# elu + 1 of the keys from two ScalarE reads of PSUM and a GpSimd addition; the late attention products spread over the first pair's units

### Which function is being tuned?

```python
xn = layernorm(x)
# graph attention
z  = einsum('ni,hif->nhf', xn, W)             # 4 heads x 256
el = einsum('nhf,hf->nh', z, a_l)
er = einsum('nhf,hf->nh', z, a_r)
e  = leaky_relu(el[src] + er[dst], 0.2)
alpha = softmax of e over the edges of one dst
gat = segment_sum(alpha * z[src], dst)
# linear attention
q, k, v = split(xn @ w_qkv)
k = elu(k) + 1.0                              # q likewise
kv, k_sum = einsum('bnhd,bnhf->bhdf', k, v), k.sum(axis=1)
attn = (q @ kv) / (q @ k_sum + 1e-6)
x = x + gat + attn @ w_o
# then x = x + ternary_ffn(layernorm(x))
```

### Which lines change?

The keys' `elu + 1` is rewritten as `relu(k) + exp(-relu(-k))`. ScalarE reads each bank of PSUM twice, once for `relu(k)` and once for `relu(-k)`, and frees the bank after the second read; it then takes the exponential, with no wait for VectorE. GpSimd adds the two parts, ahead of its third group of four low parts in each iteration. VectorE's `phi_min` and `phi_end` are gone. The products for `el` and `er` of the second head pair (`z_dots` of pair 1), 20 in all, are computed two to a unit of the first iteration, between `probs` and `add_gat`. `z_low(1, ...)`, five subtractions, moves from after `probs(0, 1)` to the start of the second iteration, ahead of the wait for `el_free`. The tile that takes the unused products lies in another place.

```diff
@@ gpsimd
-            with pool.Fori(1 + ZU // QUAD, EARLY // QUAD) as q:
-                lo_quad(q)
+            with pool.Fori(0, 2) as j:
+                for i in range(2 * KT // QUAD):
+                    if i == KT // QUAD:
+                        for nt in range(NT):
+                            pool.wait_ge(k_pos, j * NT + (nt + 1))
+                            pool.wait_ge(k_exp, j * NT + (nt + 1))
+                            pool.tensor_tensor(k_sb[:, nt, :], tmp[:, nt, :], k_sb[:, nt, :], ALU.add).then_inc(k_ready, 1)
+                    lo_quad(j * (2 * KT // QUAD) + (1 + ZU // QUAD + i))
@@ scalar, copy_k and exp_k
-                    act.activation(tmp[:, nt, :], ps[:P, nt, :], ACT.Copy).then_inc(bank_free, 1)
+                    act.activation(tmp[:, nt, :], ps[:P, nt, :], ACT.Relu).then_inc(k_pos, 1)
+                    act.activation(k_sb[:, nt, :], ps[:P, nt, :], ACT.Relu, scale=-1.0).then_inc(bank_free, 1)
...
-                    act.wait_ge(k_min, j * NT + (nt + 1))
-                    act.activation(k_sb[:, nt, :], k_sb[:, nt, :], ACT.Exp).then_inc(k_exp, 1)
+                    act.wait_ge(bank_free, (j * 2 + Z_CH) * NT + (nt + 1))
+                    act.activation(k_sb[:, nt, :], k_sb[:, nt, :], ACT.Exp, scale=-1.0).then_inc(k_exp, 1)
@@ vector
-            def z_dots(c, nt):
+            def z_dots(c, nt, heads=(0, 1)):
...
-                for a in range(2):
+                for a in heads:
...
-            def phi_min(j, nt):
-                dve.wait_ge(bank_free, (j * 2 + Z_CH) * NT + (nt + 1))
-                dve.tensor_scalar(k_sb[:, nt, :], tmp[:, nt, :], 0.0, None, ALU.min).then_inc(k_min, 1)
-
-            def phi_end(j, nt):
-                dve.wait_ge(k_exp, j * NT + (nt + 1))
-                dve.scalar_tensor_tensor(k_sb[:, nt, :], tmp[:, nt, :], 1.0, k_sb[:, nt, :],
-                                         ALU.add, ALU.max).then_inc(k_ready, 1)
...
             for j in range(2):
+                if j == 1:
+                    for nt in range(NT):
+                        z_low(1, nt)
                 dve.wait_ge(up, 1)
                 dve.wait_ge(el_free, j * 2 + 2)
                 scores(0, j)
                 scores(1, j)
                 probs(0, j)
-                if j == 1:
-                    for nt in range(NT):
-                        z_low(1, nt)
+                if j == 0:
+                    dve.wait_ge(alr_late_in, 2 * 16)
                 for u in range(UPS):
-                    if u == PHI_UNIT:
-                        for nt in range(NT):
-                            phi_min(j, nt)
                     take(u, j)
                     if u + 2 < UPS:
                         scores(u + 2, j)
                     if u + 1 < UPS:
                         probs(u + 1, j)
-                    if PHI_UNIT <= u < PHI_UNIT + NT:
-                        phi_end(j, u - PHI_UNIT)
+                    if j == 0:
+                        z_dots(1, u // 2, [u % 2])
                     add_gat(u, j)
 
                 if j == 0:
-                    dve.wait_ge(alr_late_in, 2 * 16)
-                    for nt in range(NT):
-                        z_dots(1, nt)
                     dve.wait_ge(el, Z_CH * NT * ELS + 1)
                     diagonals(1)
```

More of the change, by code:

```diff
@@ L142, in gps_layer @@
         quant_rows = at("quant_rows", [P, 2, D], bf16, AREA)
-        junk = [at("junk", [P, ELS, F], f32, AREA + 30720 + 5 * 5376), at("junk_late", [P, ELS, F], f32, GAT + 5024)]
+        junk = [at("junk", [P, ELS, F], f32, AREA + 30720 + 5 * 5376), at("junk_late", [P, ELS, F], f32, FRAW)]
         centred = at("centred", [P, NT, D], f32, RAW)
@@ L212, in gps_layer @@
         rs = sem("rs")
-        k_min, k_exp, k_ready = sem("k_min"), sem("k_exp"), sem("k_ready")
+        k_pos, k_exp, k_ready = sem("k_pos"), sem("k_exp"), sem("k_ready")
         q_done, q_min, q_exp, q_ready = sem("q_done"), sem("q_min"), sem("q_exp"), sem("q_ready")
@@ L233, in gps_layer @@
         UNIT_STEPS = [5, 6, 7, 9, 10, 11, 12, 13, 14, 15]
-        PHI_UNIT = UNIT_STEPS.index(KT + 1)
         EL_STEP = 1
```

### What did one profiled run look like?

The page is one execution under the profiler, slowest core; times in us unless marked ns, Lnnn a source line. Parts: engine busy times, 40 slices in busy tenths (PEclk is TensorE's granted clock), DMA queues, the critical chain, the costliest instruction groups (busy, mean ns, idle before and its releaser), DMA issues.

```text
span 435.1 us, 7346 instructions
## 1 busy us (share of the span) xinstructions
PE 407.6 (94%) x2498; PEld 347.1 (80%) x2498; DVE 334.8 (77%) x871; ACT 180.3 (41%) x315; POOL 109.4 (25%) x96
## 2 busy tenths in 40 slices
PE   2589999999999998997999999999999999999997
PEld 1377777797888787876888777999999888888664
DVE  7889999979658799585877998356889567657783
ACT  2664464227446643623356443434443121221361
POOL 3500000000522232121323121266695002222020
PEclk9999999999999999998999999999999999999999
DMA  7924662311221211101211101346655200000034
GB/s 200 261 82 127 195 183 78 99 50 35 70 76 34 65 30 44 50 31 43 72 48 48 49 26 46 96 121 211 217 167 184 71 2 1 2 0 2 0 94 144
DMA packets 19747, 36.47 MB, mean 84 GB/s; under 512 B 2632, under 2 KB 3132, under 8 KB 19718
## 3 DMA queue, kind: packets, MB, share of 16 engines
q1 hardware_dynamic: 17442, 32.05, 25.6%
q10 hardware_dynamic: 2276, 4.05, 3.2%
HBM read 33.54 MB, written 2.56 MB: 83 GB/s over the span
## 4 chain that ended last, share of the span: by engine, by line
PE 72%; DVE 15%; DMA 5%; ACT 4%; issue 2%; SPq 1%; ACTq 0%; DVEq 0%
PE ps L1231 19%; PE ps L1232 18%; PE ps L1233 18%; PE ps L1537 4%; DVE prob L985 3%; DMA x_sb<-in_x 3%; DMA f_raw<-in_ffn_weights 2%; PE ps L1349 2%; PE ps L1424 2%; DVE junk_late L880 2%; PE ps L1370 2%; DVE k_sb L953 2%; DVE pt_lo L993 2%; DVE exp_a L983 2%; DVE score L964 1%
## 5 line engine op out<-in xcount | busy, mean ns | idle before, releaser
L349 POOL TENSOR_TENSOR w_lo<-w_raw,w_hi 128x512 fp32r<-128x512 f32 x36 | 50.6, 1411 | 222.0 <-ACT w_hi L390 222.0
L1231 PE MATMUL ps<-w_hi,act_hi 128*125 128x512 f32 x240 | 98.6, 411 | 1.0 <-ACT counts L493 0.7
L1232 PE MATMUL ps<-w_lo,act_hi 128*125 128x512 f32 x240 | 95.7, 399 | 0.0
L1233 PE MATMUL ps<-w_hi,act_lo 128*125 128x512 f32 x240 | 95.5, 398 | 0.0
L390 ACT ACTIVATE w_hi<-w_raw 128x512 fp32r<-128x512 f32 x52 | 32.7, 632 | 57.7 <-PE ps L1233 56.3
L1231 PEld LDWEIGHTS ps<-w_hi,act_hi 128*125 128x125 f32 x240 | 45.4, 189 | 11.3 <-issue 1.2
L1233 PEld LDWEIGHTS ps<-w_hi,act_lo 128*125 128x125 f32 x240 | 45.0, 188 | 11.7
L1232 PEld LDWEIGHTS ps<-w_lo,act_hi 128*125 128x125 f32 x240 | 45.2, 188 | 9.8
L1231 PE MATMUL ps<-act_hi,w_hi 128*128 128x312 f32 (+1 forms) x128 | 39.7, 310 | 0.0
L1232 PE MATMUL ps<-act_lo,w_hi 128*128 128x312 f32 (+1 forms) x128 | 39.1, 306 | 0.0
L1233 PE MATMUL ps<-act_hi,w_lo 128*128 128x312 f32 (+1 forms) x128 | 39.1, 306 | 0.0
(11 more groups left out here) (201 smaller groups left out, 850.9 us busy)
## 6 DMA issues: line engine op xcount, KB each, us to landing
w_raw<-in_weights SPq DMA_DIRECT2D x80, 256.0 KB, 2.8
f_raw<-in_ffn_weights SPq DMA_DIRECT2D x18, 256.0 KB, 3.4
f_raw<-in_ffn_weights ACTq DMA_DIRECT2D x14, 256.0 KB, 2.9
x_sb<-in_x SPq DMA_DIRECT2D x5, 448.0 KB
out<-x_sb SPq DMA_DIRECT2D x9, 224.0 KB
alr_first<-in_a_lr SPq DMA_DIRECT2D x1, 448.0 KB
bias_sb<-in_bias SPq DMA_DIRECT2D x1, 448.0 KB
x_sb<-in_x SPq DMA_DIRECT2D x5, 52.0 KB
```

The costliest lines, as they stand in the source:

```text
L349: pool.tensor_tensor(w_lo[:, s, :], w_raw[:, s, :], w_hi[:, s, :].bitcast(f32), ALU.subtract).then_inc(w_ready, 1)
L1231: pe.matmul(dst, a[0], b[0], start=first, stop=False)
L1232: pe.matmul(dst, a[0], b[1], start=False, stop=False)
L1233: return pe.matmul(dst, a[1], b[0], start=False, stop=last)
```

### How long did it take before?

| | |
|---|---|
| median of 3 runs | 435.91 us |
| span of the profiled execution | 435.1 us |
| PE busy | 407.6 us (94%) |
| DVE busy | 334.8 us (77%) |
| ACT busy | 180.3 us (41%) |
| POOL busy | 109.4 us (25%) |
| PE, share of the chain that ended last | 72% |
| DVE, share of that chain | 15% |
| the loop (`j` = 0 and 1), from the span's start | about 101 to 280 us |
| transposes (L1370) of two successive units without a wait, start to start | 5.80 us (173.97 to 179.77) |
| the transposes of one unit that DVE held up | 6.97 us after those before (141.95 to 148.92) |
| copy of one key tile from PSUM by ACT (L509) | 2.54 us for five |
| exponentials of the five key tiles (L515) | 2.72 us |

### What was expected?

TensorE was taken to set the time through both iterations, except where VectorE holds it up. The terms -4.7 (boundary), -0.8 (second iteration) and +3.8 (first iteration) summed to -1.7 us, so 434.2 us, range 430.8 to 437.8 us.

### Faster or slower?

Run time went up by 1.1%.

The changed kernel takes 440.32 us (median of six runs, 439.41 to 441.64) against 435.87 us for the kernel before in the same comparison. The ratio is 1.0109, 95% interval 1.0081 to 1.0137: slower by about 1.1%.

A forecast was written before the change was run, and what follows sets the result against it.

The forecast's parts named there:

- Between the iterations: Boundary of the two iterations: moving VectorE's twenty products removes a 2.9 us wait and slow work behind it, gaining 4.7 us.
- The wait at the additions: One unit's scores and probabilities, delayed by GpSimd's five back-to-back additions: a 2 to 3 us wait replacing three shorter ones.
- the case that the prediction named for the other side: Additions and two delayed subtractions hit score, maximum, probability; TensorE idles over 3 us per iteration, clock falls: 438.5 us; slower, chance 0.21.
- The clock behind it: TensorE's clock falling after over 3 us idle in each iteration, as at the boundary; claimed only in the 438.5 us case.
- The second iteration: Second iteration: VectorE loses its key work, one wait at the additions replaces three shorter ones; gain about 0.8 us.
- The first iteration: First iteration: two products in all ten units, VectorE 6.4 us a unit against TensorE's 5.8; loss of 3.8 us.
- ScalarE's doubled reads: Second iteration: with five more reads, ScalarE delivers its exponentials about 1 us later, just when GpSimd runs its five additions.

### Why was the prediction wrong?

The prediction was 434.2 us, range 430.8 to 437.8 us, from three terms: 4.7 us won between the two iterations of the loop, 0.8 us won in the second, 3.8 us lost in the first. Measured were 440.32 us, slower by 1.1%. A unit is in what follows the attention work of one head and one tile, ten to an iteration; a wait is one of TensorE before a unit's transposes.

The main cause of the slower time is that GpSimd's ten additions of the keys' two parts and VectorE's operations on two SBUF tiles exclude each other: one unit in each iteration kept TensorE waiting 4.9 us. Without the additions the kernel took 431.95 us against 434.95 us before, 0.8% faster; its loop was 8.8 us shorter than the changed kernel's. With operations of the same size on one tile in their place, which occupy GpSimd as long, it was equally short. The Trainium skill, in SBUF — State Buffer, section Who interferes with whom, states that a VectorE instruction with two SBUF inputs contends with a GpSimd instruction that reads SBUF. By the same page's section SBUF: two separate sides, the one that starts first has the shared ports for its whole instruction and the other fully blocks. The traces agree for a GpSimd operation with two inputs (VectorE's 0.16 us operation took 1.18 us); against GpSimd operations with one input, which read SBUF too, VectorE lost 0.2 to 0.4 us on three operations and nothing on the others, and there the measurement decides. The Trainium skill warns in Perfetto Trace Analysis, section Optimizing Scalar/DVE Operations, that moving work between these two engines might not help. The runs agree: here the keys' part of the change alone cost 2.1%.

**Between the iterations: right.** The prediction took away a 2.9 us wait and the slow products and matmuls behind it, 4.7 us in all. From the last unit's transposes of one iteration to the first of the next TensorE took 28.09 us where it had taken 32.82: 4.7 us.

**The wait at the additions: the step that failed.** The prediction said that the additions would collide with "the scores and probabilities of one unit, a wait of 2 to 3 us in place of three shorter ones", and made of it a gain of 0.8 us in the second iteration. The wait was 4.9 us in each iteration, and the second iteration lost 3.3 us. The prediction counted only the operations on whole tiles. VectorE's chain for one unit has six operations with two SBUF operands, three of them on 125x1, and five of the six were held. The score, the maximum and the probabilities took 0.48, 1.07 and 0.94 us longer than alone, 2.5 us together, which is the 2 to 3 us forecast. Two of the small ones took 0.72 and 1.02 us longer, 1.7 us that the prediction put at nothing. The rest is 0.6 us by which the keys' new ScalarE work made the unit later: 2.5 + 1.7 + 0.6 is 4.8 of the 4.9 us. This is the case that the prediction named for the other side, with the two small operations added: the additions collide with one operation after the other, TensorE idles over 3 us in each iteration and its clock falls, 438.5 us; the measured time lies 1.8 us above even that.

**The clock behind it: left out of the sum.** After the wait the granted clock was 0.58 over 3 us, and the next unit took 7.5 us in the first iteration and 7.7 in the second, instead of 5.9: 3.4 us together. The prediction had charged this at the place between the iterations, where it went away, and only in its rival at the two places where it arose.

**The second iteration**, then: a gain of 0.8 us forecast, a loss of 3.3 us measured (68.63 against 65.35 us). The two short waits in later units went, which gave back 2.46 us with the slower matmuls behind them; the third grew from 1.0 to 4.9 us, and this and the clock took 5.74.

**The first iteration: right in direction, short in size.** A loss of 3.8 us was forecast from the products' two operations in each unit (6.4 us of VectorE work against TensorE's 5.8) and the wait; 6.4 us were lost. The forecast of the waits, 6.3 us in all, came near the measured 6.9 by luck: the wait at the additions was about twice as long, and beside it there were two of 1.0 us and not three or four. The forecast started from 2.5 us of waits, half of the total, where the first iteration had 2.1. So the waits rose by 4.8 us in place of 3.8, and the low clock, which the sum left out, added the 1.5 us that make most of the rest. The late products alone, with the keys left on VectorE, made the kernel 0.3% faster (433.67 us): 4.7 us won between the iterations, 3.6 lost in the first.

**ScalarE's doubled reads: a small cost.** With the additions left out and ScalarE's work unchanged the unit that had been late took 7.55 us against 6.97 before; which of ScalarE's changes makes the 0.6 us, the second read or the later exponentials, no run tells. With the additions on VectorE, and all else as in the changed kernel, it took 434.97 us against 436.23 before, so the rewriting of `elu + 1` is not what cost the time; where the sum is taken is.

The theory of how the additions cost was itself corrected by a run. Laid singly behind GpSimd's subtractions instead of five in a row, they were expected to give 433 us; the kernel took 442.86. The row was only part of the fault: without it the second iteration was 1.7 us shorter, the first 3.4 us longer. Each of GpSimd's two-operand operations can catch one of VectorE's, a pair of them catches two in one unit, and in the first iteration, with the two products in each unit, that made a second long wait, of 3.1 us.

### What carries over to other kernels?

Before work goes from VectorE to GpSimd, count in the trace how many of VectorE's operations with two SBUF operands, the tiny ones too, lie one behind the other while GpSimd would run two-operand operations, and charge each up to most of a GpSimd operation (here 0.5 to 1.1 of some 1.3 us); spreading GpSimd's work can lower that count in one unit and raise it in others. Add the low clock behind any wait of TensorE that is as long as one which the same trace shows followed by a low clock. Work at a boundary where TensorE waits is worth moving even onto a nearly full engine, but the waits that it makes there have to be set against it: here 3.6 of 4.7 us.

### What did the runs show of the hardware?

- A VectorE operation of 0.16 us on 125x1 took 1.18 us while GpSimd ran a row of two-operand additions (1.40 us each on average): the price is near that of the other engine's operation, not its own.
- A GpSimd operation on one SBUF tile, as long as an addition (1.49 against 1.40 us mean), delayed three of VectorE's two-operand operations by 0.2 to 0.4 us and the others not at all.
- TensorE's granted clock stayed at 1.00 after a wait of 1.6 us in the kernel with the additions left out, and was 0.55 over the 3 us after one of 2.0 us in the kernel with the late products alone, where the next unit took 7.5 us in place of 5.9.
